# Moving GpSimd and VectorE work around the projection, all of k on ScalarE, and filler products in the prologue

## What was changed

g_cur is copied in position 4 and not 5; the stabilizing sum, the denominators and the product that makes hid go from VectorE to GpSimd, the two fused operations as two plain ones each; VectorE's mask product of position 5 comes in position 4, ahead of the scans; the denominator reciprocals move to positions 5 and 6. ScalarE evacuates k in all positions. In the prologue TensorE gets 46 products of the identity with itself, the first q and k products come earlier, and x_cur is copied ahead of rs3.

```diff
 TOP_STEPS = 7
 LAST = B * PAIRS - 1
-K_ON_DVE = (1, 3, 7)
+BUSY = (12, 2, 8, 18, 4, 2)
+
+K_ON_DVE = ()
 def xlstm_moe_attention(nc, x, W, b4, ib, scale, rW1, rb1, ln_g, ln_b, rW2, rb2,
...
                                pattern=[[-1, 128]], channel_multiplier=1).then_inc(s["ident_ready"], 1)
             pool.memset(mhalf[:, :], -0.5).then_inc(s["consts"], 1)
             pool.memset(eps_var[:, :], 1e-5).then_inc(s["consts"], 1)
+            pool.memset(eps_run[:, :], 1e-6).then_inc(s["consts"], 1)
             pool.memset(eps_ms[:, :], D * 1e-8).then_inc(s["consts"], 1)
             for e in range(NE):
                 pool.memset(expert[:, e:e + 1], e).then_inc(s["consts"], 1)
             pool.memset(goh[:, :], 0.0).then_inc(s["consts"], 1)
-            pool.wait_ge(s["consts"], 12)
+            pool.wait_ge(s["consts"], 13)
             def root(dst, src, eps, out, ready, done, q):
                 pool.tensor_tensor(out[:, :], src, eps, ALU.add).then_inc(s[ready], 1)
...
                 pool.wait_ge(s["oz_ready"], q + 1)
                 pool.wait_ge(s["ei_ready"], q + 1)
                 pool.tensor_tensor(e_z[:, :], e_i[:, :], g_z[:, :], ALU.mult).then_inc(s["ez_ready"], 1)
+
+
+            def stabilized(q, out_done):
+                pool.wait_ge(s["m_ready"], q + 1)
+                pool.tensor_tensor(eps_m[:, :], run_m[:, :], eps_run[:, 0:1].to_broadcast([128, T]),
+                                   ALU.mult).then_inc(s["em_ready"], 1)
+                pool.wait_ge(s["em_ready"], q - 1)
+                pool.wait_ge(s["n_ready"], q + 1)
+                if out_done is not None:
+                    pool.wait_ge(s["out_ps"], out_done)
+                pool.tensor_tensor(run_n[:, :], run_n[:, :], eps_m[:, :], ALU.add).then_inc(s["nm_ready"], 1)
+
+            def denominators(q):
+                pool.wait_ge(s["oz_ready"], q + 1)
+                pool.wait_ge(s["nm_ready"], q + 1)
+                pool.tensor_tensor(go_n[:, :], g_o[:, :], run_n[:, :], ALU.mult).then_inc(s["gn_ready"], 1)
+                pool.wait_ge(s["gn_ready"], q - 1)
+                pool.tensor_tensor(dn[:, :], go_n[:, :], run_n[:, :], ALU.add).then_inc(s["dn_ready"], 1)
+
+            def hidden(q):
+                pool.wait_ge(s["c_ready"], q + 1)
+                pool.wait_ge(s["rdn_ready"], 4 * q + 4)
+                pool.tensor_tensor(hid[:, :], run_c[:, :], rdn[:, :], ALU.mult).then_inc(s["h_ready"], 1)
             def tokens_in(q):
                 pool.tensor_copy(x_cur[:, :], x_hT[:, :]).then_inc(s["xcur_ready"], 1)
...
             def summed(n, p, b):
                 pool.wait_ge(s["om_ready"], n + 1)
-                if p == 0:
-
-                    if not (isinstance(b, int) and b == 0):
-                        pool.wait_ge(s["out_ps"], b)
-                    pool.wait_ge(s["gT_ready"], b + 1)
                 pool.tensor_tensor(o_sum[:, p * T:(p + 1) * T], o_m[:, 0:T], o_m[:, T:2 * T],
                                    ALU.add).then_inc(s["osum_ready"], 1)
-                if p == 0:
-                    pool.tensor_copy(g_cur[:, :], g_T[:, :]).then_inc(s["gcur_ready"], 1)
             def cycle(b, p, q2, q1, q0):
                 n = PAIRS * b + p
...
                     tokens_in(q2)
                 if q2 is not None and p == 3:
                     rsqrt(rs3, mv3, ve3, "mv3_ready", "ve3_ready", "rs3_ready", q2)
-                if q1 is not None and p == 4:
-                    input_times_z(q1)
+                if p == 4:
+
+                    out_done = None if isinstance(b, int) and b == 0 else b
+                    if q1 is not None:
+                        input_times_z(q1)
+                        stabilized(q1, out_done)
+                    else:
+                        pool.wait_ge(s["out_ps"], out_done)
+                    pool.tensor_copy(g_cur[:, :], g_T[:, :]).then_inc(s["gcur_ready"], 1)
+                    if q1 is not None:
+                        denominators(q1)
+                if q1 is not None and p == 7:
+                    hidden(q1)
                 if exists(n - 1):
                     scaled(n - 1, (p - 1) % PAIRS, 0)
                     scaled(n - 1, (p - 1) % PAIRS, 1)
...
             pool.wait_ge(s["scale_ready"], 1)
             hidden_scaled(0)
             rsqrt(rs2, mv2, ve2, "mv2_ready", "ve2_ready", "rs2_ready", 0)
-            rsqrt(rs3, mv3, ve3, "mv3_ready", "ve3_ready", "rs3_ready", 0)
             pool.wait_ge(s["xhT_ready"], 1)
             tokens_in(0)
+            rsqrt(rs3, mv3, ve3, "mv3_ready", "ve3_ready", "rs3_ready", 0)
             rsqrt(rs1, mv1, ve1, "mv1_ready", "ve1_ready", "rs1_ready", 2)
             for p in range(PAIRS):
                 cycle(0, p, 1, 2, 3)
...
             def cycle(b, p, q2, q1, q0):
                 n = PAIRS * b + p
-                if exists(n - 5):
+                if exists(n - 5) and p != 5:
                     masked(n - 5, b if p >= 5 else b - 1)
                 if p == 5 and exists(n - PAIRS):
...
                     forget_chunk(q1, 3)
                 if q2 is not None and p == 4:
                     gates(q2)
+                if p == 4 and exists(n - 4):
+
+                    masked(n - 4, b)
                 if q1 is not None and p == 4:
                     scans(q1)
-                    stabilized(q1)
-                    denominators(q1)
                 if q0 is not None and p == 5:
                     normed_in(q0)
                 if q1 is not None and p == 6:
...
                     factors(n - 1, (p - 1) % PAIRS, b if p >= 1 else b - 1)
                 if q0 is not None and p == 2:
                     moments_in(q0)
-                if q1 is not None and p == 4:
+                if q1 is not None and p == 5:
                     denominator_chunk(q1, 0)
                     denominator_chunk(q1, 1)
-                if q1 is not None and p == 5:
+                if q1 is not None and p == 6:
                     denominator_chunk(q1, 2)
-                if q1 is not None and p == 6:
                     denominator_chunk(q1, 3)
-                    hidden(q1)
                 if q0 is not None and p == 7:
                     forget_add(q0)
                     forget_chunk(q0, 0)
             dve.wait_ge(s["x_first"], 16)
-            dve.wait_ge(s["consts"], 12)
+            dve.wait_ge(s["consts"], 13)
             moments_in(0)
             normed_in(0)
             moments_in(1)
...
         @block.tensor
         def _(pe):
             pe.wait_ge(s["ident_ready"], 1)
-            pe.wait_ge(s["w_first"], 16 * 3)
...
                 if q0 is not None and p == 6:
                     forget_input(q0)
+
+            def busy(count):
+                for _ in range(count):
+                    pe.matmul(ps_t[0][:, 0:128], ident[:, :], ident[:, :], start=True, stop=True)
+
+            busy(BUSY[0])
+            pe.wait_ge(s["w_first"], 16 * 3)
             normed_t(0, ps_v)
+            busy(BUSY[1])
             forget_input(0)
             output_z(0, ps_s[0])
             normed_t(1, ps_v)
             pe.wait_ge(s["th_ready"], 1)
             forget_input(1)
             output_z(1, ps_s[0][:, 512:1024])
+            busy(BUSY[2])
             hidden_t(0, ps_s[1])
+            busy(BUSY[3])
             pe.wait_ge(s["w_small"], 16 * NSMALL)
             routed_t(0, ps_v)
             router_hidden(0, ps_v)
+            pe.wait_ge(s["w_in"], 16 * 5)
+            pe.wait_ge(s["xcur_ready"], 1)
+            pe.wait_ge(s["oz_ready"], 1)
+            qk_proj(0, ps_s[0])
+            busy(BUSY[4])
             pe.wait_ge(s["hr_ready"], 1)
             router_hidden_t(0, ps_v)
             pe.wait_ge(s["th_ready"], 2)
             logits(0)
-            pe.wait_ge(s["w_in"], 16 * 5)
-            pe.wait_ge(s["xcur_ready"], 1)
-            pe.wait_ge(s["oz_ready"], 1)
-            qk_proj(0, ps_s[0])
             v_proj(0, ps_t[1])
             pe.wait_ge(s["lg_ready"], 1)
             choices_t(0, ps_v)
+            busy(BUSY[5])
             pe.wait_ge(s["expand_ready"], 2)
             pe.wait_ge(s["hrT_ready"], 1)
             masks(0)
```

More of the change, by code:

```diff
@@ L91, in xlstm_moe_attention @@
         dn = sb("dn", [128, T])
+        eps_run = sb("eps_run", [128, 2])
+        eps_m = sb("eps_m", [128, T])
+        go_n = sb("go_n", [128, T])
         rdn = sb("rdn", [128, T])
@@ L158, in xlstm_moe_attention @@
         stats1 mv1_ready ve1_ready rs1_ready xn_ready xn_ps xnT_ready fi_ps th_ready ei_ready oz_ps oz_ready
-        sfa_ready sf_ready m_ready n_ready nm_ready dn_ready rdn_ready ez_ready c_ready h_ready
+        sfa_ready sf_ready m_ready n_ready nm_ready em_ready gn_ready dn_ready rdn_ready ez_ready c_ready h_ready
         h_ps ssq_ready htok_ready ms_ready rms_ready h3_ready x1_ready stats2 mv2_ready ve2_ready rs2_ready xn2_ready
```

## What the kernel has to compute

```python
# layer 0: gated recurrence along the tokens
i = 10*tanh((pre_i + bias)/10); f = -softplus(pre_f); o = sigmoid(pre_o); tz = tanh(z)
m = max(f + m, i); c = f_s*c + i_s*tz; n = f_s*n + i_s; h = o * c/(n + 1e-6)   # per token
x = x + rms_norm(h) * scale
# layer 1: router, then attention of 16 heads of 8 features for each of 8 experts
gates = two best of 8 experts, softmax, renormalized
for each expert: q, k, v = x@w + b; p = softmax(q k^T / sqrt(8)); acc += gate * ((p v) @ ow + ob)
x = x + acc
```

## Where the time went without the edit

| what | value |
|---|---|
| time, median of 3 | 1068.47 us (1067.67 to 1072.94) |
| profiled execution | 1067.42 us, span 1065.5 us, mean granted clock 0.957 |
| TensorE busy | 966.9 us (91%) |
| VectorE busy | 855.4 us (80%) |
| ScalarE busy | 830.6 us (78%) |
| GpSimd busy | 698.0 us (66%) |
| chain that ended last | TensorE 63%, VectorE 13%, ScalarE 12%, issue 8%, GpSimd 2% |
| granted clock, 20 to 40 us (prologue) | 0.50 |

### Profiler output for the unedited kernel

One profiled execution on the slowest core, in us unless ns is written; L12 is line 12 of the kernel. 1 busy time (PEld: TensorE's weight loads), 2 busy tenths in 40 slices (PEclk: granted clock), 3 DMA queues, 4 the chain that ended last, 5 costly groups with the idle time before them and its releaser, 6 DMA issues.

```text
span 1065.5 us, 33544 instructions
## 1 busy us (share of the span) xinstructions
PE 966.9 (91%) x12222; PEld 718.1 (67%) x12222; DVE 855.4 (80%) x2199; ACT 830.6 (78%) x2646; POOL 698.0 (66%) x846
## 2 busy tenths in 40 slices
PE   2678989899898998989999898998989989899998
PEld 1456666677666676666766666676666767767776
DVE  5787888888787887878978788888878888787764
ACT  2377969689696877969779696897969789697975
POOL 2156768668575766757667586686767677576765
PEclk8698999999998998989989899999999999999999
DMA  6000000000000000000000000000000000000000
GB/s 195 1 2 2 2 7 0 5 0 0 5 0 5 0 0 5 0 5 0 3 2 0 5 0 5 0 0 5 0 5 0 0 6 2 7 2 7 1 7 7
DMA packets 9503, 7.94 MB, mean 7 GB/s; under 512 B 1896, under 2 KB 8176, under 8 KB 9456
## 3 DMA queue, kind: packets, MB, share of 16 engines
q1 hardware_dynamic: 9024, 7.04, 2.1%
q10 hardware_dynamic: 432, 0.26, 0.1%
HBM read 5.20 MB, written 2.10 MB: 7 GB/s over the span
## 4 chain that ended last, share of the span: by engine, by line
PE 63%; DVE 13%; ACT 12%; issue 8%; POOL 2%; DMA 0%; DVEq 0%; ACTq 0%; POOLq 0%
PE ps_mv L878 20%; PE ps_mv L1031 17%; PE ps_s L1001 16%; PE ps_t L1017 9%; ACT prob L410 7%; DVE negmax L690 4%; ACT probT L418 3%; POOL prob L260 1%; DVE q_m L672 1%; DVE s_f L533 1%; DVE run_m L543 1%; DVE run_n L544 1%; ACT sq L368 1%; DVE o_m L709 1%; ACT k_m L403 1%
## 5 line engine op out<-in xcount | busy, mean ns | idle before, releaser
L260 POOL TENSOR_TENSOR prob<-prob,fac 128x512 f32<-128x512 f32 x512 | 519.8, 1047 | 284.4 <-DVE fac L703 284.3
L410 ACT ACTIVATE prob<-ps_s,negmax 128x256 f32<-128x256 f32 x1024 | 478.2, 487 | 83.3 <-DVE negmax L690 83.2
L690 DVE TENSOR_REDUCE negmax<-ps_s 128x2 f32<-128x512 f32 x512 | 330.3, 684 | 43.1 <-PE ps_s L1001 39.8
L418 ACT ACTIVATE probT<-ps_t 128x1024 f32<-128x1024 f32 x253 | 263.1, 1040 | 71.1 <-PE ps_t L1017 69.9
L1001 PE MATMUL ps_s<-k_m,q_m 64*128 64x256 f32 x2048 | 279.7, 398 | 26.1 <-DVE xs L713 13.7
L1031 PE MATMUL ps_mv<-probT,v_m 128*64 128x256 f32 x2016 | 256.7, 396 | 2.8 <-ACT probT L418 2.8
L1001 PEld LDWEIGHTS ps_s<-k_m,q_m 64*128 64x128 f32 x2048 | 179.0, 188 | 83.4 <-POOL prob L260 28.7
L410 ACT ACTIVATION_READ_ACCUMULATOR prob<-ps_s,negmax 128x1 f32 x1024 | 224.0, 219 | 0.0
L1031 PEld LDWEIGHTS ps_mv<-probT,v_m 128*64 128x64 f32 x2016 | 153.7, 143 | 85.6 <-issue 12.7
L1017 PEld LDWEIGHTS ps_t<-ident,prob 64*128 64x128 f32 x4048 | 154.9, 138 | 47.5 <-issue 42.1
L1017 PE MATMUL ps_t<-ident,prob 64*128 64x64 f32 x4048 | 176.9, 226 | 0.7 <-ACT probT L418 0.7
(11 more groups left out here) (131 smaller groups left out, 803.3 us busy)
## 6 DMA issues: line engine op xcount, KB each, us to landing
out<-xs SPq DMA_DIRECT2D x16, 128.0 KB, 1.8
xs<-in_x SPq DMA_DIRECT2D x1, 640.0 KB, 9.6
q_w<-in_qW SPq DMA_DIRECT2D x1, 512.0 KB, 4.9
k_w<-in_kW SPq DMA_DIRECT2D x1, 512.0 KB, 5.7
v_w<-in_vW SPq DMA_DIRECT2D x1, 512.0 KB, 6.5
v_b<-in_vb SPq DMA_DIRECT2D x1, 512.0 KB, 7.3
o_w<-in_oW SPq DMA_DIRECT2D x1, 512.0 KB, 8.0
w_gates<-in_W ACTq DMA_DIRECT2D x1, 256.0 KB, 3.3
```

The costliest lines, as they stand in the source:

```text
L260: pool.tensor_tensor(pr, pr, bc(fac[:, u * 4 + 2 * h:u * 4 + 2 * h + 2], T), ALU.mult).then_inc(s["scaled_ready"], 1)
L410: act.activation(prob[u][:, c * T:(c + 1) * T], ps_s[r][:, c * T:(c + 1) * T], ACT.Exp, bias=negmax[:, u * 4 + c:u * 4 + c + 1], accum_out ...
L418: act.activation(dst, src[:, :].rearrange("p (o i q) -> p o i q", o=2, q=64), ACT.Copy).then_inc(s["pT_ready"], 1)
L690: dve.tensor_reduce(negmax[:, u * 4 + 2 * h:u * 4 + 2 * h + 2], ps_s[r][:, h * 512:(h + 1) * 512].rearrange("p (c k) -> p c k", c=2), AX.X ...
```

## Measured

Change in run time: -4.9%.

The kernel takes 1017.28 us (1017.16 to 1018.49), against 1069.83 us for the kernel before over the runs taken with it: a ratio of 0.951 (0.948 to 0.954). The profiled execution took 1017.35 us, span 1014.9 us.

A forecast was written before the change was run, and what follows sets the result against it. The prediction saw positions five and six bound by TensorE standing still twice, not by its work. 1068 - 71 + 10 - 5 = 1002, plus 6 us for new waits, gave 1008 us, range 982 to 1040.

The forecast's parts named there:

- the prediction's reading of the gap: Positions five and six: TensorE waits 2.29 us while ScalarE's g_T write awaits GpSimd's copy, queued behind four scalings; 30.3 us in all.
- The low clock: Right behind the gap, products run at the lower clock: about 1.9 us a sequence, some 27 us over fourteen.
- The residual sum xs: TensorE waits 1.14 us for VectorE's sum, 13.7 us in all; the change lets VectorE reach it about 1.9 us earlier.
- the transposes that read it come over a position later: GpSimd starts that position's scaling about 2 us later, but its readers on TensorE come more than a position afterwards.
- 6 us for all new waits: Allowance of 6 us added to the sum for waits that appear behind the removed ones.
- k on ScalarE: Three more evacuations of 0.47 us a sequence on ScalarE, 20 us; half charged, 10 us, for its idle time.
- The prologue: Before the first scores: filler products hold the clock up, first q and k products leave the chain's end; about 5 us less.
- The main term: Positions five and six: nearly all of 44 us of TensorE waits plus 27 us of lower clock, 71 us, comes back.

## Afterwards

### Why the prediction was right, and which terms were off

The time fell from 1069.83 to 1017.28 us, a ratio of 0.951 (0.948 to 0.954); forecast were 1008 us and a range of 982 to 1040.

**The main cause is the copy of g_cur, made one position earlier on GpSimd.** Before, the copy stood on GpSimd behind four scalings (4.04 us) and a sum (0.72 us), and GpSimd had waited 4.51 us for VectorE's factors ahead of the scalings; until the copy was done ScalarE could not write the new g_T, and until g_T was written TensorE could not start the v product of position 5, for 2.3 us in each of fourteen sequences. Behind the gap TensorE ran at the lower of its two clocks, 1.2 GHz (granted clock 0.50), in nine of the twelve inner sequences. With nothing but this copy moved, the kernel before went to 1012.74 us (from 1067.52 us beside it); with nothing but this copy put back, the kernel after went to 1105.09 us, above the 1072.72 us of the kernel before beside it. So the prediction's reading of the gap, which the trace showed with no releaser, as the chain GpSimd copy, ScalarE g_T, TensorE v product was right.

**The low clock was rightly counted as part of the gap's price.** Three of the twelve inner sequences before had no low clock, and there position 5 took 10.21 us, against 11.90 us as the mean of the twelve: 1.69 us of clock a sequence, against the 1.9 us forecast. Position 5 gave back 69 us over all sequences, wait and clock together, of the 71 us forecast. With the copy early the same stretch of 64 us shows a granted clock of 1.00 instead of 0.97. The Trainium skill (TensorE: Matmul & The Clock Gate, "What's actually happening") says that the chip sets this clock by how busy TensorE has been recently; the traces agree: 0.50 in a stretch right behind a gap of 2.3 us (535 to 538 us), and full clock behind waits of 1.0 to 1.2 us. Three of the twelve sequences kept the full clock behind the same gap, and why these three did is not shown.

**The residual sum xs: right, but its worth was lost again.** VectorE reached it 1.9 us earlier, as forecast (0.02 and not 1.94 us after position 5's first score product), and TensorE's wait of 1.14 us went: position 5 is 8.07 us with the copy alone and 7.02 us in the whole change, about 16 us over all sequences. A new wait in position 6 took as much back, and the whole change is no faster (1017.28 us) than the copy alone (1012.74 us). Which of the moves on VectorE brought xs forward was not run apart.

**The step that failed: "the transposes that read it come over a position later", so that GpSimd's later scaling would cost nothing, and 6 us for all new waits.** The transposes indeed did not wait. But position 6 grew from 7.42 to 8.68 us, in sequences 0 to 12 about 1.26 x 13 = 16 us. Ahead of its last four score products there TensorE waits until VectorE has emptied two of its output buffers, one by a product with the mask (o_m) and one by the copy of the next mask. VectorE came late to these two. Two things stood ahead of them. The change put two reciprocals at the end of position 5, one more than before: with both taken out, position 6 fell to 8.03 us and the kernel to 1010.24 us. And x_n, the input norm of a later sequence, took 1.43 us instead of 0.60 us: its products take 0.34 us each where GpSimd is idle, and 0.43 and 1.08 us where it is scaling, which it now is at that time. The Trainium skill (SBUF — State Buffer, "Who interferes with whom") says that a VectorE operation of x_n's kind can run in a two-port mode, and that it and a GpSimd operation then exclude each other for a whole instruction. The trace agrees: 1.08 us is about as long as one of GpSimd's scalings, 1.04 us, and in sequences 1 to 12 each of x_n's two products ends 0.08 us after a scaling ends. That this is what leaves the other half of the wait is read from the traces alone; no run isolated it.

**k on ScalarE: the sign was right, 10 us were charged, and about 4.5 us were paid.** With k of three positions back on VectorE the kernel took 1012.78 us, and the three positions behind them lost 0.32 us a sequence together. ScalarE's idle time took in more than the half that was assumed.

**The prologue: 5 us were credited, and it brought 1.35 us, hardly clear of the spread.** With the prologue of before the kernel took 1018.63 us. The clock did stay higher with the filler products: 0.92 from 20 to 30 us and 0.76 from 30 to 40 us, against 0.50 in the kernel before. But the first scores came only 3 us earlier, and the first sequence gave some of it back.

The forecast added up 71 us regained, 10 us for k, 5 us for the prologue and 6 us for new waits, and came out 9 us low. The new wait in position 6 cost 16 us and not 6, the prologue brought 3.65 us less than credited and position 5 about 2 us less, while k cost 5.5 us less than charged; together these make about 10 us. The main term was read rightly. That the sum came as close as it did is in part luck, since the overcharge for k hid a third of the other misses.

### What to carry to other kernels

A small copy in an in-order queue costs what stands in front of it, not its own 0.40 us: look at the engine that frees a buffer, and move the freeing ahead of its bulk work, if possible into time when that engine stands idle (here 4.51 us), before moving any work between engines. Work handed to another engine is paid twice if it stands ahead of something there that is waited for (undoing the copy alone made the rest of the change slower than the start) or if it makes that engine run beside the first one's operations. A wait with the last releaser's name on it is a hint only: shift one candidate, and see whether the wait shrinks.

### What the runs showed of the hardware that was not expected

The same two VectorE products of 128x128 took 0.34 us each in the kernel where GpSimd was idle beside them, and 0.43 and 1.08 us in every inner sequence of the kernel where it was scaling probabilities; each then ended 0.08 us after one of the scalings. A TensorE gap of 1.0 to 1.2 us in each sequence left the granted clock at 1.00 through the sequences, while gaps of 1.14 and 2.29 us a short way apart brought 0.50 in nine of twelve inner sequences and left 1.00 in the other three, and gaps of 5.4 us brought 0.50 in all twelve.
